# Softmax denominators of the self-attention pairs issued inside the next pair's scores instead of ahead of its values products

## The edit

`denominators(g - 1)` moves from just ahead of the `weigh` calls of pair `g` to the point between the second and the third chunk of pair `g`'s scores. Seven of the eight groups move (those of pairs 1, 3, ... 13, issued in pairs 2, 4, ... 14); that of pair 15 stays. All products, operands and waits on semaphores are the same.

```diff
@@ -1027,6 +1027,8 @@
                     beside = {0: (0, (4, 0)), 1: (1, (4, 1)), 2: (2, (4, 2)), 3: (3, (4, 3))}
                 for c in range(TB):
                     scores(g, c, *beside.get(c, ()))
+                    if c == 1 and g >= 1:
+                        denominators(g - 1)
 
             def side_before(g):
 
@@ -1083,8 +1085,6 @@
                     if not spread and g + 1 < NPAIR:
                         turn_pair(g + 1)
                     side_behind(g)
-                    if g >= 1:
-                        denominators(g - 1)
                     for c in range(TB):
                         weigh(g, c)
                         if g == 3 and c == 0:
```

## The computation

```python
def _attn(xq, xc, Wq, Wk, Wv, Wo, bo):
    q = (xq @ Wq).reshape(B, N, HEADS, D_HEAD)
    k = (xc @ Wk).reshape(B, S, HEADS, D_HEAD)
    v = (xc @ Wv).reshape(B, S, HEADS, D_HEAD)
    scores = jnp.einsum('bnhd,bshd->bhns', q, k) * D_HEAD ** (-0.5)
    attn = jax.nn.softmax(scores, axis=-1)
    out = jnp.einsum('bhns,bshd->bnhd', attn, v).reshape(B, N, HEADS * D_HEAD)
    return out @ Wo + bo

x = _L0_xattn_ref(x, ctx_768, ...)
...
x = _attn(_ln(x, g1, b1), _ln(x, g1, b1), Wq1, Wk1, Wv1, Wo1, bo1) + x
x = _attn(_ln(x, g2, b2), context, Wq2, Wk2, Wv2, Wo2, bo2) + x
x = _geglu_ff(_ln(x, g3, b3), Wp, bp, Wf, bf) + x
```

## Baseline

| | before |
|---|---|
| median of 3 runs | 436.43 us (435.84 to 436.69) |
| the profiled execution's own time | 436.55 us |
| its span in the profile | 434.7 us |
| granted TensorE clock | 1.0 of full speed |
| PE busy | 416.4 us, 96% |
| DVE busy | 269.5 us, 62% |
| ACT busy | 246.9 us, 57% |
| POOL busy | 228.4 us, 53% |
| chain that ended last | PE 81%, DVE 11%, ACT 4%, issue 2%, POOL 1% |

### Profiler output for the unedited kernel

The page is one execution under the profiler, slowest core; times in us unless marked ns, Lnnn a source line. Parts: engine busy times, 40 slices in busy tenths (PEclk is TensorE's granted clock), DMA queues, the critical chain, the costliest instruction groups (busy, mean ns, idle before and its releaser), DMA issues.

```text
span 434.7 us, 7112 instructions
## 1 busy us (share of the span) xinstructions
PE 416.4 (96%) x2652; PEld 278.1 (64%) x2652; DVE 269.5 (62%) x502; ACT 246.9 (57%) x547; POOL 228.4 (53%) x245
## 2 busy tenths in 40 slices
PE   8999999999999999999999999999889899999897
PEld 5644664576655766565666586555669667766597
DVE  2676836686884667557766745804965665566354
ACT  3855465565558465565565506647743777486333
POOL 5688101037884699346664547667332746566010
PEclk9999999999999999999999999999999999999999
DMA  7700000000000100000000100002001000000001
GB/s 240 248 2 2 2 2 0 2 0 2 0 2 1 38 2 0 2 0 2 0 2 0 50 8 32 2 0 75 0 2 48 2 0 2 2 1 2 0 2 48
DMA packets 8145, 8.89 MB, mean 20 GB/s; under 512 B 560, under 2 KB 6384, under 8 KB 8112
## 3 DMA queue, kind: packets, MB, share of 16 engines
q1 hardware_dynamic: 8112, 8.45, 6.2%
HBM read 7.92 MB, written 0.52 MB: 19 GB/s over the span
## 4 chain that ended last, share of the span: by engine, by line
PE 81%; DVE 11%; ACT 4%; issue 2%; POOL 1%; POOLq 0%
PE PV L813 13%; PE ST L782 11%; PE ST L401 6%; PE M L759 4%; PE ST L784 4%; PE ST L859 2%; ACT PT L1579 2%; PE ST L933 2%; PE ST L735 2%; DVE maxw L1983 2%; PE DEN L827 2%; PE ST L905 2%; PE ST L961 2%; PE ST L737 2%; PE M L846 2%
## 5 line engine op out<-in xcount | busy, mean ns | idle before, releaser
L1941 DVE TENSOR_REDUCE maxw<-M 128x1 f32<-128x512 f32 x128 | 83.8, 688 | 35.1 <-PE M L759 34.7
L1361 POOL TENSOR_TENSOR psums<-psums,PT 128x1024 f32<-128x1024 f32 x32 | 76.5, 2390 | 2.5
L1357 POOL TENSOR_TENSOR psums<-PT 128x1024 f32<-128x1024 f32 x16 | 38.2, 2388 | 74.0 <-ACT PT L1532 73.8
L782 PE MATMUL ST<-R 64*128 64x512 f32 x384 | 71.8, 400 | 0.5 <-DVE R L1977 0.5
L813 PE MATMUL PV<-PT,V 128*64 128x512 f32 x256 | 58.7, 599 | 0.0
L1380 POOL TENSOR_TENSOR PT<-PT,maxw 128x512 f32<-128x512 f32 x32 | 34.6, 1082 | 44.7 <-DVE maxw L1990 44.7
L782 PEld LDWEIGHTS ST<-R 64*128 64x128 f32 x384 | 46.5, 184 | 17.2 <-issue 11.5
L759 PE MATMUL M<-R 64*128 64x512 f32 x128 | 55.8, 447 | 0.0
L1579 ACT ACTIVATE PT<-ST,maxw 128x154 f32<-128x154 f32 x96 | 36.0, 394 | 19.8 <-DVE maxw L1983 19.6
L1532 ACT ACTIVATE PT<-ST 128x512 f32<-128x512 f32 x64 | 34.5, 595 | 9.6 <-PE ST L784 9.4
L813 PEld LDWEIGHTS PV<-PT,V 128*64 128x64 f32 x256 | 16.9, 136 | 35.3 <-issue 35.2
(11 more groups left out here) (310 smaller groups left out, 889.9 us busy)
## 6 DMA issues: line engine op xcount, KB each, us to landing
Wo<-in_wo SPq DMA_DIRECT2D x2, 512.0 KB, 6.4
xnT<-in_xT SPq DMA_DIRECT2D x2, 256.0 KB, 3.2
psums<-in_sel SPq DMA_DIRECT2D x1, 512.0 KB, 6.4
X<-in_x SPq DMA_DIRECT2D x1, 512.0 KB, 7.7
w<-in_w SPq DMA_DIRECT2D x2, 256.0 KB, 7.9
PT<-in_wq SPq DMA_DIRECT2D x1, 512.0 KB, 8.5
PT<-in_wk SPq DMA_DIRECT2D x1, 512.0 KB, 8.6
PT<-in_wv SPq DMA_DIRECT2D x1, 512.0 KB, 7.8
```

The lines of the kernel that those rows point to most:

```text
L782: return pe.matmul(u[:, h, :], R[head(h), g % 3, part_k, 1, k], R[head(h), g % 3, part_q, 0, :], start=(n == 0), stop=False)
L1357: ins = pool.tensor_tensor(u, p[:, 0], p[:, 1], ALU.add)
L1361: ins = pool.tensor_tensor(u, u, p[:, c], ALU.add)
L1941: dve.tensor_reduce(maxw[:, g % 2, 0, at:at + 1], take()[:, :], AX, ALU.max, negate=True).then_inc(m_free, 1)
```

## Timing with the edit

Change in run time: +0.28%.

| | before | after |
|---|---|---|
| median of 11 runs each, side by side | 436.43 us (435.84 to 436.88) | 437.69 us (436.99 to 438.0) |
| ratio | | 1.0028, 95% interval 1.0019 to 1.0038 |
| span of the profiled execution | 434.7 us | 435.2 us |
| PE busy | 416.4 us | 417.0 us |
| DVE busy | 269.5 us | 267.3 us |

The changed kernel is slower by 1.26 us. The two spans differ by only 0.5 us because the stretch ahead of pair 2 was 0.57 us shorter in the profiled execution of after (112.49 against 113.06 us), where the two kernels issue the same work. From the first score product of pair 2 to that of pair 15 it is 173.78 us before and 174.93 us after: +1.15 us, and behind it 147.89 and 147.80 us. So the whole difference lies in the stretch of pairs that the diff touches.

What follows compares the result with a forecast made beforehand. The prediction took TensorE as the bound in the self-attention pairs, so dense packing of its queue counts. Its terms, +2.8 - 0.6 - 0.9 = +1.3 us, gave 437.7 us, range 435.0 to 439.5.

Steps and rivals of the forecast that it cites:

- 2.8 for the seams: Scores of pairs 2, 4, ... 14: two new changes of tiling per pair, about 0.20 us each, 7 x 0.40 = +2.8 us.
- 0.6 for pair 14: Pair 14, without projection: of TensorE's waits through VectorE's 0.42 and 0.69 us, the backlog of about 0.6 us goes.
- 0.9 for scattered waits: Other six changed pairs: scattered waits for the maxima's banks may return 0.15 us each, 0.9 us in all.
- 0.43 PE ST L782: First score product behind the values: holds 0.43 us where one alone otherwise takes about 0.23, so about 0.20 us per seam.
- the time given to VectorE and ScalarE: Denominators' 0.99 us within the scores lets VectorE catch up with the maxima; in an ordinary pair it gives nearly nothing.

## Review

### Why the forecast time was right, and which of its terms were not

The measured 437.69 us is the forecast 437.7, and the direction was reasoned from what caused it: TensorE is the bound, and a group of full-array products (over all 128 rows) put in the middle of products in 64-row tiles costs changes of tiling (seams). But all three terms of the sum, 2.8 for the seams, 0.6 for pair 14 and 0.9 for scattered waits, were mis-sized, and one was missing; the errors cancel.

**The main cause is the seam: about 0.20 us net in each of seven pairs, 1.4 us in all.** Behind the last 64-row product the denominators start after 0.43 us, where the next 64-row product had started after 0.23; from the third chunk's first product to its first one that subtracts the maxima it takes 0.80 us before and 0.81 after, though before a loss of about 0.1 us from a wait for a bank of the maxima falls there, and after as much from the way back. With the same seven groups behind the fourth chunk, where the stream of 64-row products ends anyway, the kernel took 436.20 us beside 436.21 of the kernel before, and four of the changed pairs took the same as before within 0.01 us. With the denominators at the old place and only a small full-array product in the middle of the scores the kernel took 3.2 us more (2.7 us in the trace's pairs), 0.42 us in each of the ordinary pairs; out and back are at least 0.31 us of that (an estimate: such a product holds 0.11 us at most in full-array work). "TensorEngine Tiling (Array Packing)", section "Key Properties", of the Trainium skill says that changing the tiling mode drains TensorE; the trace agrees, with these 0.20 us net for one group put between 64-row products.

**The step that failed: the old place was taken to have no seam.** The forecast priced two new seams for each group at 0.20 us each, 7 x 0.40 = 2.8 us, and nothing for the place that the group left, between full-array work and the values products. But there too the denominators start 0.32 us behind the last full-array product (pair 6), where such products follow each other at 0.23, and the values start 0.54 us behind the group's second four products, which had started 0.45 us behind the first four. About 0.13 us of a group's 0.99 us is the price of such edges (0.99 less two slots of 0.43 us, that of the values products; an estimate), and the move saved it at the old place. The two new edges are then about 0.20 + 0.13 = 0.33 us, somewhat under the 0.40 forecast. Net, the term is 1.4 us and not 2.8. The forecast's reading of one seam, "0.43 PE ST L782" against 0.23, was right: two products start together there, one in each half of the rows, but two such products hold 0.23 us elsewhere.

**That the time given to VectorE and ScalarE returns little was right in the ordinary pairs, but not for the reason given.** The forecast said that the projection waits 0.25 us for the exponentials of the third chunk, which start only once that chunk's scores end. It does not wait for them: in pairs 1 to 13, before and after, what stands behind the scores starts 0.42 or 0.43 us behind the last 64-row product, and so did the denominators when they stood there, which need no exponential; ScalarE had ended 0.2 us earlier. The 0.25 us are part of the change of tiling. ScalarE's idle time ahead of those exponentials grew from about 0.5 to 1.75 us, and pairs 2, 4, 8 and 10 kept 0.18 to 0.20 us of loss: the time given to ScalarE returned nothing there. The 0.9 us that scattered waits of six pairs were to give back came to about 0.5 us, and nearly all of it in two pairs: pair 12 (0.1 us) and pair 6 (0.3 us, by another way than the maxima's banks alone, told in the last section).

**Pair 14 returned 0.1 us and not 0.6.** The forecast took TensorE's wait for VectorE there, 0.42 and 0.69 us of maxima, for a backlog of 0.6 us that would go. VectorE's pieces did leave the chain, as forecast, but sixteen short weight products that had run in its shadow moved onto it, 0.98 us. To take a wait's whole backlog as the gain forgot what else was to be done before the same point.

**What was missing: 0.40 us in pair 9.** The forecast had no term for what stands between the scores and the denominators' old place, which is issued 1.2 us later in a changed pair. In pair 8 that is the projection that ScalarE reads ahead of the inverse of the batch's denominators; VectorE's steps of the inverse end some 0.8 us later, and run into the maxima of pair 9, whose two banks stay full while TensorE waits. With pair 8's group alone put back, pair 9 fell from 12.80 to 12.39 us, and the kernel took 436.74 us, 0.53 above the kernel before (436.21) and not 1.26. With the group behind the scores the projection is as late, and pair 9 takes 12.80 us as well.

The sum as measured by pairs: 7 x 0.20 = 1.4 for the seams, -0.3 in pair 6, -0.1 each in pairs 12 and 14, +0.4 in pair 9, in all +1.3 us; the two traces differ by 1.15 us over these pairs, the medians by 1.26. The forecast had 2.8 - 0.6 - 0.9. Its direction stood on the seam; that the middle of its range was met is luck, since a seam term 1.4 us too high met returns 0.9 us too high and a loss of 0.4 us left out.

### What to carry to other kernels

Where TensorE is the bound, count the changes of tiling at the place to which work is moved and at the place that it leaves: here a group in the middle of 64-row products cost 0.20 us more than beside full-array work, and the pause gave the other engines less than that back. Moving work forward in a queue also delays everything between the new place and the old one; list who reads that, and what they do next. And idle time that the profile puts down to an engine need not be a wait for it: compare it with a place where nothing is waited for. Here the same 0.43 us stood behind the 64-row products in either case.

### What the runs showed of the hardware that was not expected

VectorE's subtraction of two SBUF operands (L1918) took 2.81 us before and 1.39 us after, in pair 5, where nothing was moved; its first instance, of the same shape, took 0.69 us in both kernels. The timelines of GpSimd and VectorE, before:

```profile
160.63 4.80 POOL L1361 TENSOR_TENSOR psums<-psums,PT 128x1024 f32<-128x1024 f32 x2
163.18 2.81 DVE L1918 TENSOR_TENSOR xl<-xnT,xh 128x512 fp32r<-128x512 f32 x1
```

After:

```profile
161.40 5.18 POOL L1361 TENSOR_TENSOR psums<-psums,PT 128x1024 f32<-128x1024 f32 x2
162.94 1.39 DVE L1918 TENSOR_TENSOR xl<-xnT,xh 128x512 fp32r<-128x512 f32 x1
```

Before, GpSimd's second addition had begun 0.1 us ahead of it (163.08 us), ran to 165.43, and VectorE ended 0.56 us behind that. After, GpSimd was at the end of its first addition (to 163.78 us); VectorE ended 0.55 us behind it, and this time GpSimd's second addition was the one that was drawn out, from 2.4 to 2.7 us. So the two did not share the time: the later one ended a little less than its own 0.69 us behind the end of the earlier one. "SBUF — State Buffer", section "SBUF: two separate sides", of the Trainium skill says that the pair of ports that VectorE's instructions with two SBUF inputs and GpSimd's use is locked for a whole instruction and the other is blocked; the two traces agree. The 1.4 us decided whether VectorE was late for pair 6's maxima: the last product of pair 6's second chunk (L784) starts 2.63 us behind the pair's first before and 2.19 after. The same relief stood with the denominators behind the scores (the subtraction took 1.41 us, pair 6 differs by -0.29 us). With only the small product in, the subtraction took 2.79 us and pair 6 had no relief (+0.39 us). GpSimd's additions are later by 0.8 us in the changed kernel; that this comes from the side work of pair 4, which stands ahead of the denominators' old place and feeds GpSimd's normalisation, fits the order of the code but was not run by itself.
